# Low parts of the edge attributes made pair by pair, between the two gathers of each pair

### Which function is being tuned?

```python
# graph layer: 100,000 edges sorted by dst, 6,250 nodes, 256 features, 64 edge attributes
dk = silu(edge_attr @ Wdk.T + bdk)
dv = silu(edge_attr @ Wdv.T + bdv)
attn = jnp.sum(q[dst] * k[src] * dk, axis=1)
attn = silu(attn) * cosine_cutoff(edge_weight)
msg = v[src] * dv * attn[:, None]
agg = segment_sum(msg, dst, num_segments=6250)
out = x + agg @ Wo.T + bo
# a mixture of eight experts follows; it is not touched
```

### What does the change do?

The semaphores of `ea_lo` become one for each pair instead of one for each group; GpSimd makes `ea_lo` of one pair (128 columns) between the two gathers of that pair, instead of that of two pairs (256 columns) behind the second gather of the even pair. SyncE, before it loads attributes again, and TensorE, before its products, wait for their own pair's semaphore. Rounding stays by groups.

```diff
-            ea_split = each("ea_split")
+            ea_split = [sem(f"ea_split{p}") for p in range(PAIRS)]
...
-                        group_done(sp, ea_split, half - 1, p // 2)
+                        group_done(sp, ea_split, half - 1, p)
...
-                def rest_of_edges(half, g):
-                    group_done(pool, ea_rounded, half, g)
+                def rest_of_edges(half, p):
+                    group_done(pool, ea_rounded, half, p // 2)
                     pool.sem_inc(gate_pool, 1)
-                    two = slice(2 * g, 2 * g + 2)
-                    pool.tensor_tensor(ea_lo[:, two, :], ea_in[:, two, :], ea_hi[:, two, :].bitcast(F32),
-                                       ALU.subtract).then_inc(ea_split[g], 1)
+                    pool.tensor_tensor(ea_lo[:, p, :], ea_in[:, p, :], ea_hi[:, p, :].bitcast(F32),
+                                       ALU.subtract).then_inc(ea_split[p], 1)
...
                         for u in (2 * p, 2 * p + 1):
                             pool.indirect_dma_start(kv_in[:, u, :], None, kv_table,
                                                     bass.IndirectOffsetOnAxis(ap=src_i[:, h, u:u + 1], axis=0)) \
                                 .then_inc(kv_landed[u], 16)
-                        if p % 2 == 0:
-                            rest_of_edges(half, p // 2)
+                            if u % 2 == 0:
+                                rest_of_edges(half, p)
...
-                    group_done(pe, ea_split, half, p // 2)
+                    group_done(pe, ea_split, half, p)
```

### What did one profiled run look like?

One profiled execution on the slowest core, in us unless ns is written; L12 is line 12 of the kernel. 1 busy time (PEld: TensorE's weight loads), 2 busy tenths in 40 slices (PEclk: granted clock), 3 DMA queues, 4 the chain that ended last, 5 costly groups with the idle time before them and its releaser, 6 DMA issues. The chain is left out here.

```text
span 2627.8 us, 62050 instructions
## 1 busy us (share of the span) xinstructions
PE 2157.3 (82%) x13532; PEld 1690.8 (64%) x13533; DVE 1923.0 (73%) x5485; ACT 1392.8 (53%) x2628; POOL 1478.9 (56%) x1509
## 2 busy tenths in 40 slices
PE   0766289999999999999999997750089999999895
PEld 0555166666666666666666665650089999899895
DVE  6555389999999999999999996552046566656653
ACT  0444067777777777776777762332244544454452
POOL 0333377777778877787878875007714345424421
PEclk9878699999999999999999998755589999999897
DMA  4346277777777777777777873327222333333234
GB/s 128 93 103 103 58 218 229 225 231 224 228 233 228 229 229 230 227 234 225 232 227 233 232 209 104 161 115 257 104 70 42 77 74 71 62 58 73 33 49 126
DMA packets 286563, 412.92 MB, mean 157 GB/s; under 512 B 75931, under 2 KB 214825, under 8 KB 286294
## 3 DMA queue, kind: packets, MB, share of 16 engines
q0 software_dynamic: 93120, 268.16, 36.6%
q1 hardware_dynamic: 184262, 137.22, 18.8%
q10 hardware_dynamic: 9152, 7.23, 1.3%
HBM read 341.05 MB, written 77.82 MB: 159 GB/s over the span
## 5 line engine op out<-in xcount | busy, mean ns | idle before, releaser
L942 POOL DMA_INDIRECT kv_in<-kv_table,src_i x864 | 822.2, 952 | 256.3 <-issue 240.0
L1084 DVE TENSOR_TENSOR kv_in<-kv_in,dkv 128x1024 f32<-128x1024 f32 x432 | 525.7, 1217 | 13.2 <-ACT dkv L984 13.0
L1048 PE MATMUL agg_ps<-kv_in,onehot 128*128 128x256 f32 x1728 | 476.2, 398 | 11.0 <-DVE agg L1125 8.5
L984 ACT ACTIVATE dkv<-dkv 128x1024 f32<-128x1024 f32 x432 | 435.1, 1007 | 81.9 <-PE dkv L1022 76.2
L1644 POOL DMA_INDIRECT acc<-weighed,row_i x106 | 167.8, 1583 | 426.5 <-DVEq L1826 398.6
L1048 PEld LDWEIGHTS agg_ps<-kv_in,onehot 128*128 128x128 f32 x1728 | 293.4, 189 | 82.8 <-issue 42.1
L1752 ACT ACTIVATE h<-h_ps,b_cols 128x256 f32<-128x256 f32 x424 | 176.0, 466 | 313.9 <-PE h_ps L1704 313.6
L1112 DVE CUSTOM_DVE_ANT_0 kv_in<-kv_in,q_ps 128x256 f32<-128x256 f32 x864 | 325.6, 413 | 5.1 <-PE q_ps L1038 4.6
L1037 PE MATMUL q_ps<-q_hi,onehot_t 128*128 x864 | 269.6, 334 | 15.0 <-issue 8.5
L1037 PEld LDWEIGHTS q_ps<-q_hi,onehot_t 128*128 128x128 f32 x864 | 162.6, 188 | 175.2 <-issue 175.2
L1102 DVE TENSOR_SCALAR onehot<-iota_free,meta_in,factor 128x128 f32<-128x128 f32 x864 | 269.8, 372 | 0.2
(11 more groups left out here) (255 smaller groups left out, 4687.4 us busy)
## 6 DMA issues: line engine op xcount, KB each, us to landing
rel_in<-rel_rows SPq DMA_DIRECT2D x216, 128.0 KB
ea_in<-in_edge_attr_t SPq DMA_DIRECT2D x864, 32.0 KB
slot_x<-zero SPq DMA_DIRECT2D x16, 952.0 KB, 15.2
xs<-slot_x SPq DMA_DIRECT2D x55, 272.0 KB, 3.1
kv_in<-kv_table,src_i POOLq DMA_INDIRECT x864
kv_table<-kv_out SPq DMA_DIRECT2D x49, 256.0 KB
w_raw<-in_w POOLq DMA_DIRECT2D x12, 1024.0 KB
agg<-in_x SPq DMA_DIRECT2D x7, 896.0 KB, 16.0
```

The lines of the kernel that those rows point to most:

```text
L942: pool.indirect_dma_start(kv_in[:, u, :], None, kv_table, bass.IndirectOffsetOnAxis(ap=src_i[:, h, u:u + 1], axis=0)) \
L984: act.activation(dkv[:, p % 3, :, :], dkv[:, p % 3, :, :], ACT.Silu).then_inc(dkv_silu[p % 3], 1)
L1048: mm = pe.matmul(agg_ps[:, 0:D], onehot[:, p % 3, k, :], kv_in[:, 2 * p + k, D:2 * D], start=(k == 0), stop=(k == 1))
L1084: dve.tensor_tensor(kv, kv, dkv[:, p % 3, :, :], ALU.mult).then_inc(kv_made[p % 3], 1)
```

### What were the times without the change?

| what | number |
|---|---|
| median of three runs (lowest, highest) | 2620.28 us (2618.7, 2627.96) |
| profiled execution: its own time, its span | 2629.49 us, 2627.8 us |
| granted TensorE clock over the span | 0.913 |
| first and last start of a gather of the edge stage | 325.0 us, 1570.4 us |
| gathers, `ea_lo` subtractions in it | 864, 216 |
| busy over the span: TensorE, VectorE, ScalarE, GpSimd | 82%, 73%, 53%, 56% |

### What happened to the run time?

Run time went up by 0.57%.

| what | before | after |
|---|---|---|
| median of 20 runs (lowest, highest) | 2623.11 us (2615.37, 2632.86) | 2637.43 us (2626.93, 2661.16) |
| ratio to before, 95% interval | | 1.0057 (1.0039 to 1.0076) |
| profiled execution: its own time, its span | 2629.49 us, 2627.8 us | 2637.26 us, 2635.5 us |
| first VectorE product of the edge stage to the last | 335.29 to 1576.31 us: 1241.0 us | 326.61 to 1581.34 us: 1254.7 us |

The kernel became slower by 14.3 us. The products of the edge stage lie 13.7 us further apart than before, so the loss arises inside that stage; between the two profiled executions the whole span grew by only 7.7 us, because in the one after the stage began 8.7 us sooner (and what lies behind the stage took 2.7 us more).

A forecast was written before the change was run, and what follows sets the result against it. TensorE was taken to set the pace at 5.62 us a group; GpSimd's 5.65, plus 0.16, less 0.11, made 5.70 us, 11 us over 216 groups, mostly absorbed by slack and lead: 2621 us, range 2611 to 2634.

The forecast's parts named there:

- GpSimd's list: GpSimd's work for a group of two pairs in the edge stage, predicted to grow from 5.65 to 5.70 us.
- a subtraction of 128 columns: GpSimd's new subtraction for one pair, estimated at 0.455 us; two instead of one add 0.16 us a group.
- The odd pair's low part: Said to come some 1.6 us later, with TensorE wanting it only about 4.7 us after today's subtraction begins.
- the longer list: GpSimd's added work in the edge stage, +0.05 us a group, 11 us over 216 groups.
- GpSimd's slack: GpSimd's spare time in the edge stage, put at about 0.1 us a group.
- the gathers' lead: GpSimd's gathers were said to run about three pairs ahead of their use.
- the engine that sets the pace: Said to be TensorE where the change acts, at 5.62 us for a group of two pairs.
- The strongest way to the slower side: GpSimd already the pace where nothing disturbs, 11 us coming through whole: 2636 us; slower by over 0.5% had chance 0.14.
- some waits for the rounding: Within the 2636 us case, a few GpSimd waits for the rounding one gather earlier; no separate size given.

### Why the prediction missed

**The cause.** The change is slower because it puts GpSimd's subtraction on top of VectorE's one-hots (the weighted one-hot matrices), and a gather on top of VectorE's factors (the small products that give the weights), and these then take longer. As long as GpSimd is ahead and the ring of gathered rows is full, its first gather of a pair starts a fixed time behind the sums of TensorE (0.81 to 0.84 us over pairs 18 to 48), and VectorE's one-hots keep their place relative to the same sums. A subtraction right behind that gather therefore meets the one-hots of every pair. Over pairs 12 to 48 two one-hots take 0.73 us instead of 0.61 and a factor 0.31 us instead of 0.16. VectorE has no room for that, as it was already busy for 117.61 of 120 us before: a pair takes 3.09 us instead of 2.88, until GpSimd falls behind at one of its pauses of 1.7 to 2 us. In two traces of the changed kernel such stretches make about 12 of 13.7 us (pairs 0 to 48: 9.5, pairs 180 to 204: 2.6) and 14.8 of 15.4 us of the stage's loss. Keeping the old subtraction of 256 columns and only moving it between the gathers of the even pair cost 61 us at the median (2685.18 us) and 29 us in the fastest run, without a longer list; keeping the new pairwise subtractions but moving them behind both gathers gave the first 48 pairs back their old 139 us (149.4 in the changed kernel), with one-hots and factors as short as before. How the loss of a pair divides between subtraction and gather was read from the trace (0.12 us for one-hots, 0.15 us for factors); no run separates the two.

**What held, and what held in part.** GpSimd's list was mis-sized only slightly. The prediction said 0.455 us for a subtraction of 128 columns and 5.70 us for a group of two pairs; measured are 0.474 us and 5.74 us, the rest of it because the gather behind a subtraction takes 0.97 us instead of 0.95. The odd pair's low part came in time, as predicted: between 600 and 1500 us TensorE never waited for it. The prediction also said that the longer list would fit into GpSimd's slack and the gathers' lead. The slack was not enough: outside these slow stretches GpSimd hardly waits any more, and its 2.87 us a pair set the pace. The lead was used up: from 5.4 us between the end of a pair's gathers and VectorE's product, it fell to about 3.6 us, where VectorE waits for a gather to land 30 times in 900 us. Yet there the stage lost only about 1 to 2 us to before. Why so little, though GpSimd's 2.87 us a pair exceed the undisturbed 2.84 us of before, can be seen in stretches of 12 pairs: beside its usual 34.1 us, before has one of about 35.4 us roughly every 51 pairs, with a GpSimd gap of about 2 us, and most of these gaps are not seen while GpSimd lags. So the longer list does cost something, and about as much is won back from these gaps. What makes them was not tried.

**The step that failed.** "It fits into the slack and the lead, so little reaches the end" counted GpSimd's time alone, as if where an instruction stands on GpSimd could not change how long an instruction of VectorE takes. The cost of that on VectorE was put at nothing; it measured 0.27 us a pair where the ring was full, and 9.5 us of time over the first 48 pairs. And the prediction took TensorE for the engine that sets the pace: over 360 to 480 us VectorE was just as busy before (117.61 us of 120 against 117.47), and after the change VectorE is at 119.02 us and TensorE at 112.86. The trace of before had the sign: the 14 pairs whose one-hots happened to meet a subtraction for over 0.2 us took 0.87 us on the mean, the other 418 took 0.62. Most subtractions of before (191 of 216) met VectorE's large product instead, which reads its second operand from PSUM and took 1.22 us either way. Where subtraction and one-hots meet, the one-hots look held until the subtraction's end: in 57 of 59 such pairs of the changed kernel, and in all 375 with the pairwise subtraction behind both gathers, one of the two one-hots ends 0.06 to 0.11 us behind it. The Trainium skill (SBUF — State Buffer, § SBUF: two separate sides) has a rule for this: VectorE and GpSimd share a pair of SBUF ports under an exclusive lock, which a VectorE instruction wants in a two-port mode, or with two inputs in SBUF against a GpSimd instruction that reads SBUF, and whoever comes second waits. The one-hots fit that rule (1.14 us on the mean against a subtraction of 256 columns, 0.73 us against one of 128), the product with an operand in PSUM too; that the one-hots run in a two-port mode no run here shows. The long factors beside gathers are less clear: in the changed kernel 27 of the 28 of over 0.2 us that begin inside a gather end 0.82 to 0.84 us behind the gather's start, as if held until then, but no run separates what in a gather they wait for.

**The rival named.** The strongest way to the slower side was GpSimd as the pace where nothing disturbs, with 11 us of longer list and some waits for the rounding coming through whole: 2636 us. The time came out so, at 2637.43, but mostly by another way, and that the two numbers agree is luck: GpSimd does set the pace in the quiet stretches, but they lost only about 1 to 2 us to before. Longer waits for the rounding did not come: GpSimd was idle for 11.9 us ahead of 432 subtractions, where it was 6.2 us ahead of 216, 0.03 us each in both. The range ended at 2634 us, 3.4 us short, because no term for the collision was in it.

**Not settled.** With the pairwise subtractions behind both gathers the kernel took 2641.09 us, since from pair 60 on it settled in a phase where subtraction and one-hots meet again, at 35.1 us for 12 pairs, and stayed there. Both engines keep the same pace in it, VectorE busy for 899.17 of 900 us (600 to 1500 us) and GpSimd's gaps nearly all the 0.16 and 0.30 us that it always has, and which of the two holds the other is not separated. A place where the longer list meets the one-hots in no phase was not found, so the cost of the length alone is known only from the quiet stretches. Of the runs with the group's subtraction between the gathers only the fastest was traced, so the 61 us of the median are not laid out by stretch. GpSimd's pauses, which end every slow stretch seen, are unexplained.

### What carries over to other kernels?

Before an instruction of GpSimd is moved, look at what VectorE does in the new place, not only at the length of GpSimd's list: find the instructions in the trace of before that already happen to overlap in that way and compare their durations with the rest. Where an engine is throttled by a full ring, as GpSimd was here, its phase to the other engines can be locked, so that a bad overlap repeats for every tile; divide the stage into short stretches and compare pace and mean durations by stretch, since an average over the stage hides a slow stretch behind a quiet one. Before a free gap on one engine is filled, check that what the other engines do at that time is not lengthened by it.

### What did the runs show of the hardware?

- On GpSimd a subtraction of 128 columns takes 474 ns and one of 256 columns 751 ns: 2.16 ns a column and about 0.2 us fixed, so that halving the columns saves only 37%. The gap between two gathers is 0.30 us; with a subtraction in between, it is 0.02 us in front of it and 0.16 us behind it.
- Overlap with a GpSimd subtraction for over 0.2 us lengthened a pair of one-hots on VectorE from 0.61 us to 0.73 us (128 columns) and to 1.14 us (256 columns), one of the two ending 0.06 to 0.11 us behind the subtraction (57 of 59, and 75 of 76). A factor of two elements that starts 0.33 us into a gather was seen at 0.50 us instead of 0.15.
- While its gathers ran ahead, GpSimd paused for 1.5 to 2 us at every 102nd gather (eight times in the kernel before); while it lagged, most of these pauses were not seen.
- A pipeline of engines bound by semaphores can have two steady paces with the same instructions: 34.1 and 37.3 us for 12 pairs in one execution of the kernel with the group's subtraction between the gathers. That may also be why its runs lie as far apart as 2652.85 and 2692.69 us; only one of them was traced.
